# Expert results summed one slot after their scaling, and an edge list loaded during an earlier stage

**Profiler page.** How to read it: one execution, slowest core, us unless ns; L and a number is a source line. 1 busy time by engine, 2 the same in 40 slices (tenths; PEclk the granted TensorE clock), 3 DMA queues, 4 the chain that set the end, 5 groups by cost and what they waited for, 6 DMA issues and landing times. The chain is left out here.

```text
span 1818.7 us, 29529 instructions
## 1 busy us (share of the span) xinstructions
PE 1345.8 (74%) x8706; PEld 947.3 (52%) x8706; DVE 1253.1 (69%) x4027; ACT 716.4 (39%) x1360; POOL 829.4 (46%) x997
## 2 busy tenths in 40 slices
PE   4999200635899999994679999932898787987863
PEld 2667100634455555541467777732676566766751
DVE  5775599678576776753667777676776567667656
ACT  1222000100222222221566667511675575765753
POOL 2110000300655555554667776215777675766720
PEclk9999655557899999997799999965898898988986
DMA  3000200220333433445101110000223223333443
GB/s 103 1 0 0 93 0 0 70 70 3 106 94 98 109 92 104 104 94 136 30 25 34 32 28 23 0 16 6 38 50 84 64 55 105 78 82 89 71 56 144
DMA packets 123244, 108.35 MB, mean 60 GB/s; under 512 B 18347, under 2 KB 108633, under 8 KB 120730
## 3 DMA queue, kind: packets, MB, share of 16 engines
q1 hardware_dynamic: 84158, 65.61, 11.5%
q0 software_dynamic: 19776, 21.83, 8.1%
q10 hardware_dynamic: 19228, 19.91, 3.9%
HBM read 69.94 MB, written 37.36 MB: 59 GB/s over the span
## 5 line engine op out<-in xcount | busy, mean ns | idle before, releaser
L1602 POOL DMA_INDIRECT gat_edge_rows<-src_table,gat_edge_sidx x336 | 342.0, 1018 | 141.7 <-issue 104.0
L519 POOL DMA_INDIRECT mix_xs<-x_table,mix_from_i x152 | 152.7, 1005 | 41.5 <-issue 36.3
L614 ACT ACTIVATE mix_S<-mix_ps 128x512 f32<-128x512 f32 (+1 forms) x109 | 64.9, 596 | 220.5 <-PE mix_ps L557 213.7
L1718 PEld LDWEIGHTS gat_psum_psY<-graph_w,gat_edge_H 128*128 128x128 f32 x1024 | 141.4, 214 | 12.0 <-issue 9.6
L2027 POOL DMA_INDIRECT att_got<-y_table,att_at_i x128 | 123.7, 966 | 39.9 <-issue 39.1
L1718 PE MATMUL gat_psum_psY<-graph_w,gat_edge_H 128*128 128x128 f32 x1024 | 141.5, 298 | 0.0
L515 POOL COPY mix_from_i<-moe_fetched 128x4 int32 (+1 forms) x38 | 48.9, 1288 | 195.9 <-PE mix_psX L545 123.5
L1707 PE MATMUL gat_psum_ps<-all_xnT,graph_w 128*128 128x512 f32 x256 | 126.4, 617 | 3.9 <-ACT gat_edge_H L1629 3.9
L1727 PE MATMUL gat_psum_acc<-gat_edge_spreadv,gat_edge_LO 128*128 128x160 f32 x672 | 119.1, 325 | 8.0 <-DVE gat_sums L1797 5.9
L556 PE MATMUL mix_ps<-mix_xT,mix_w 128*128 128x512 f32 (+1 forms) x218 | 119.8, 631 | 0.7 <-issue 0.7
L565 PE MATMUL mix_acc<-mix_H,mix_w 128*128 128x512 f32 (+1 forms) x216 | 114.4, 611 | 6.3 <-DVE mix_H L646 4.4
(11 more groups left out here) (491 smaller groups left out, 3271.6 us busy)
## 6 DMA issues: line engine op xcount, KB each, us to landing
y_each<-gat_edge_ys SPq DMA_DIRECT2D x64, 256.0 KB
mix_w<-in_w13T ACTq DMA_DIRECT2D x38, 341.0 KB
gat_edge_y_sum<-y_each SPq DMA_DIRECT2D x11, 1024.0 KB, 6.6
y_table<-mix_ys SPq DMA_DIRECT2D x36, 256.0 KB, 2.5
gat_edge_rows<-src_table,gat_edge_sidx POOLq DMA_INDIRECT x336
all_xnT<-y_each SPq DMA_DIRECT2D x5, 1024.0 KB, 6.9
mix_w<-in_w2T ACTq DMA_DIRECT2D x38, 128.0 KB
x_table<-moe_ln_xn SPq DMA_DIRECT2D x16, 256.0 KB, 2.3
```

The costliest lines, as they stand in the source:

```text
L519: pool.indirect_dma_start(out=xs[:, u, c, :], out_offset=None, in_=x_table, in_offset=bass.IndirectOffsetOnAxis(ap=from_i[:, u, c:c + 1], ...
L1602: pool.indirect_dma_start(out=rows[:, u, c, :], out_offset=None, in_=src_table, in_offset=bass.IndirectOffsetOnAxis(ap=sidx[:, u, c:c + 1] ...
L1718: last = mm(psY[:, t * P:(t + 1) * P], H[:, n % 2, c, t * P:(t + 1) * P], w2[:, e * FFN_CUTS + c, :], start=False, stop=(t == GT - 1 and c ...
```

**Timings so far.**

- time, median of 3 runs: 1819.03 us (1818.84 to 1819.06)
- the profiled execution: its own time, its span: 1820.4 us, 1818.7 us
- TensorE busy: 1345.8 us (74%)
- VectorE busy: 1253.1 us (69%)
- GpSimd busy: 829.4 us (46%)
- ScalarE busy: 716.4 us (39%)

**Computes.**

```python
x = x + edge_attention(layernorm(x), adj, src, dst)       # 256 edges
x = x + moe(layernorm(x))                                 # 8 experts, top 2
x = x + masked_attention(layernorm(x), adj)
# last block, M = 32768 nodes in the graph, 8192 of them real rows
h = (x @ W_gat).reshape(M, HEADS, NUM_EXPERTS)
src, dst = edge_index with self loops                      # 2 x 524288 int32
e = leaky_relu(a_src[src] + a_dst[dst]); alpha = segment_softmax(e, dst)
scores = layernorm(segment_sum(h[src] * alpha, dst)).mean(heads)
topk_s, topk_i = top_k(scores, 2); w = softmax(topk_s)
for ei in range(4):
    g = where(topk_i == ei, w, 0).sum(-1)
    out = out + g * (gelu(x @ W1[ei] + b1[ei]) @ W2[ei] + b2[ei])
return x + out
```

**Change tried.** The edge list is loaded by one DMA at the end of the first stage's loads, into the memory of `xnT`, which is now allocated ahead of that stage. In the sweep ScalarE scales a group in the same slot as before; VectorE adds it up at the end of the next slot, and the last group behind the last flush. SyncE's order of stores, loads and outgoing stores is computed by slot. `Slot` computes the same numbers in another form.

```diff
@@ edge_attention_stage, SyncE
                 eng.dma_start(x_rows[:, X_FIRST:], x_in[:, X_FIRST:]).then_inc(s_x, 16)
+                eng.dma_start(lists, A["edge_index"].rearrange("a (p i) -> p a i", p=P).bitcast(F32)).then_inc(s_lists, 16)
@@ edge_keys_stage
-        src, dst = sp.sb("src", [P, LANE], I32), sp.sb("dst", [P, LANE], I32)
-        part, tile = (scratch[:, i * LANE:(i + 1) * LANE].bitcast(I32) for i in range(2))
+        src, dst = (lists[:, i, :].bitcast(I32) for i in range(2))
+        scratch = sp.sb("scratch", [P, 2, LANE], I32)
+        part, tile = (scratch[:, i, :] for i in range(2))
...
-                eng.dma_start(src[:], edges[0]).then_inc(s_load, 16)
-                eng.dma_start(dst[:], edges[1]).then_inc(s_load, 16)
                 eng.dma_start(router[:], A["router_wT"]).then_inc(s_router, 16)
...
-                dve.wait_ge(s_load, 32)
+                dve.wait_ge(s_lists, 16)
@@ the slots of a group
-SUM_SLOTS = (7, 8, 9)
-SUMMED = (WINDOWS - 2) * GROUPS_WINDOW + len(SUM_SLOTS)
+SUM_FIRST = 7
+ALL_SLOTS = WINDOWS * ROUND
+def weigh_at(g):
+    return ROUND * (g // GROUPS_WINDOW + 1) + SUM_FIRST + g % GROUPS_WINDOW
+def fetch_at(g):
+    stored = ROUND * (g // GROUPS_WINDOW + 1)
+    return stored if g < Y_SUMS else max(stored, weigh_at(g - Y_SUMS) + 2)
+SUMMED = sum(weigh_at(g) < ALL_SLOTS for g in range(TILES // GT))
...
-    def group_at(slot, i):
-        if i in SUM_SLOTS and slot.w >= 2:
-            return (slot.w - 2) * GROUPS_WINDOW + SUM_SLOTS.index(i)
-        if i == 0 and slot.w >= 3:
-            return (slot.w - 2) * GROUPS_WINDOW - 1
-        return None
+    def group_at(at):
+        return next((g for g in range(SUMMED) if weigh_at(g) == at), None)
@@ edge_sweep, SyncE
+            def kept_in(i):
+                units = FFN_PLAN[i - 1] if i else ()
+                return [n - 1 for n in units if n > 0] + ([FFN_UNITS - 1] if i == FFN_END else [])
             def load(g):
+                eng.wait_ge(s_based, 1)
+                for b in range(2):
+                    eng.wait_ge(s_stored[b], 16 * ((g // GROUPS_WINDOW + 1) * FFN_UNITS // 2 + 1))
                 if g >= Y_SUMS:
                     eng.wait_ge(s_out[g % Y_SUMS], 16 * (g // Y_SUMS))
...
-            for w in range(1, WINDOWS + 1):
-                first = (w - 2) * GROUPS_WINDOW
-                if w == 2:
-                    eng.wait_ge(s_based, 1)
-                if w >= 2:
-                    for b in range(2):
-                        eng.wait_ge(s_stored[b], 16 * ((w - 1) * FFN_UNITS // 2 + 1))
-                    load(first)
-                    load(first + 1)
-                for n in range(FFN_UNITS):
-                    store(w, n)
-                    if n == 1 and w >= 3:
-                        give(first - 1)
-                    if n == 3 and w >= 2:
-                        load(first + 2)
-                    if n == 11 and w >= 2:
-                        give(first)
-                    if n == 13 and w >= 2:
-                        give(first + 1)
-                        if w < WINDOWS:
-                            load(first + 3)
-                if w >= 2:
-                    give(first + 2)
+            for at in range(ALL_SLOTS + 1):
+                w, i = at // ROUND + 1, at % ROUND
+                for g in range(SUMMED):
+                    if fetch_at(g) == at:
+                        load(g)
+                if at < ALL_SLOTS:
+                    for n in kept_in(i):
+                        store(w, n)
+                g = group_at(at - 1)
+                if g is not None:
+                    give(g)
@@ edge_sweep, ScalarE
-                g = group_at(slot, i)
+                g = group_at(slot.at)
@@ edge_sweep, VectorE
-                g = group_at(slot, i)
+                g = group_at(slot.at - 1)
                 if g is not None:
                     add_group(g)
...
             for i in (ROUND - 2, ROUND - 1):
                 flush(Slot(WINDOWS, i))
+            g = group_at(ALL_SLOTS - 1)
+            if g is not None:
+                add_group(g)
```

More of the change, by code:

```diff
@@ L657, in _, with edge_attention_stage @@
             tally.read(dve)
-def edge_attention_stage(nc, k, X, A, x_rows, x_in, s_x):
+def edge_attention_stage(nc, k, X, A, x_rows, x_in, s_x, lists, s_lists):
     EDGES, HEADS, DH = 256, 4, 32
@@ L1155, in sieve_far, with edge_keys_stage @@
         link.mark(v.memset(x, 0.0))
-def edge_keys_stage(nc, k, A, keys, lo16, hi16, iota16, iota4_16, cell, rounds_of, scratch, tally, until, router, s_router):
+def edge_keys_stage(nc, k, A, keys, lo16, hi16, iota16, iota4_16, cell, rounds_of, lists, s_lists, tally, until, router, s_router):
     with ExitStack() as ctx:
         sp = Space(nc, ctx, "keys", until)
-        src, dst = sp.sb("src", [P, LANE], I32), sp.sb("dst", [P, LANE], I32)
-        part, tile = (scratch[:, i * LANE:(i + 1) * LANE].bitcast(I32) for i in range(2))
+        src, dst = (lists[:, i, :].bitcast(I32) for i in range(2))
+        scratch = sp.sb("scratch", [P, 2, LANE], I32)
+        part, tile = (scratch[:, i, :] for i in range(2))
         live = sp.sb("live", [P, LANE])
@@ L1174, in edge_keys_stage @@
         psF = sp.ps("psF", [P, 512])
-        s_load, s_iota, s_link, s_count, s_most, s_lost, s_all = (sp.sem(n) for n in ("load", "iota", "link", "count", "most", "lost", "all"))
-        edges = A["edge_index"].rearrange("a (p i) -> a p i", p=P)
+        s_iota, s_link, s_count, s_most, s_lost, s_all = (sp.sem(n) for n in ("iota", "link", "count", "most", "lost", "all"))
         with nc.Block() as block:
@@ L1206, in _ @@
                 link.done(v.memset(far[:, FAR_COLS + LANE:], 0.0))
-                dve.wait_ge(s_load, 32)
+                dve.wait_ge(s_lists, 16)
                 blocks, far_key = far[:, FAR_COLS:], far[:, FAR_COLS:FAR_COLS + LANE]
-                link.done(v.tensor_scalar(real[:], dst[:], float(SRC_NODES), None, ALU.is_lt))
-                link.mark(v.scalar_tensor_tensor(live[:], src[:], float(LAST_NODE), real[:], ALU.is_lt, ALU.mult))
-                link.done(v.scalar_tensor_tensor(real[:], dst[:], float(FAR_BIT), real[:], ALU.add, ALU.mult))
+                link.done(v.tensor_scalar(real[:], dst, float(SRC_NODES), None, ALU.is_lt))
+                link.mark(v.scalar_tensor_tensor(live[:], src, float(LAST_NODE), real[:], ALU.is_lt, ALU.mult))
+                link.done(v.scalar_tensor_tensor(real[:], dst, float(FAR_BIT), real[:], ALU.add, ALU.mult))
                 v.tensor_reduce(count[:], live[:].rearrange("p (s i) -> p s i", s=SEGMENTS), AX, ALU.add).then_inc(s_count, 1)
-                link.done(v.scalar_tensor_tensor(far_key, src[:], float(LAST_NODE), real[:], ALU.is_ge, ALU.mult))
+                link.done(v.scalar_tensor_tensor(far_key, src, float(LAST_NODE), real[:], ALU.is_ge, ALU.mult))
                 sieve_far(v, link, blocks, far[:, 0:FAR_COLS], sums)
@@ L1220, in _ @@
                 keys_i = keys[:].bitcast(I32)
[L1221 to L1224, removed]
+                link.done(v.tensor_scalar(part, dst, 2, P - 1, ALU.logical_shift_right, ALU.bitwise_and))
+                link.mark(v.tensor_scalar(tile, dst, 9, 2, ALU.logical_shift_right, ALU.logical_shift_left))
+                link.done(v.tensor_scalar(dst, dst, GT - 1, None, ALU.bitwise_and))
+                link.done(v.tensor_tensor(tile, tile, dst, ALU.bitwise_or))
                 link.mark(v.tensor_scalar(keys_i, tile, TILE_SHIFT, KEY_MARK | TILES - 1 << TILE_SHIFT, ALU.logical_shift_left,
@@ L1227, in _ @@
                 link.done(v.tensor_scalar(part, part, NODE_BITS, None, ALU.logical_shift_left))
-                link.done(v.tensor_tensor(src[:], src[:], part, ALU.bitwise_or))
-                link.done(v.tensor_tensor(keys_i, keys_i, src[:], ALU.bitwise_or))
+                link.done(v.tensor_tensor(src, src, part, ALU.bitwise_or))
+                link.done(v.tensor_tensor(keys_i, keys_i, src, ALU.bitwise_or))
                 link.mark(v.tensor_tensor(keys[:], keys[:], live[:], ALU.mult))
@@ L1346 @@
 PADDED = BEFORE + TILES + SEEN - STEP_TILES
-assert len(FFN_PLAN) == ROUND and ROUND % 2 == 0 and LEAD == 2 and sorted(set(STEP_OF)) == list(range(STEPS_ROUND))
+assert len(FFN_PLAN) == ROUND and LEAD % 2 == 0 and LEAD == 2 and sorted(set(STEP_OF)) == list(range(STEPS_ROUND))
 assert STEP_OF[-2] != STEP_OF[-1] and STEPS_ROUND % 2 == 0 and SEEN == 4 * STEP_TILES and STEPS_ALL < 64
@@ L1357, in __init__, with step_at @@
     def __init__(self, w, i):
+        self.at = ROUND * (w - 1) + i
         self.w, self.i = w, i
[L1359 to L1367, removed]
+        self.count = self.at + LEAD
+        self.u, self.turn = self.count % 2, self.count // 2
+        self.step = self.step_at(self.at)
+        self.bank = self.step % 2
+        self.first, self.last = self.step != self.step_at(self.at - 1), self.step != self.step_at(self.at + 1)
+    @staticmethod
+    def step_at(at):
```

(8 more changed lines are left out.)

**After the run.** Run time went down by 2.3%.

The changed kernel takes 1776.65 us (median of 8 runs, 1775.56 to 1778.62), against 1819.04 us for the kernel before (8 runs): ratio 0.9766, 95% interval 0.9755 to 0.9776. The profiled execution took 1779.45 us, its span is 1777.7 us.

A forecast was written before the change was run, and what follows sets the result against it. The prediction took two independent stretches, each a chain of waits on one engine, with VectorE bounding the edge keys. Its terms summed as 1819 − 11 − 20 + 4 = 1792 us, set at 1793, range 1779 to 1806.

The forecast's parts named there:

- The edge list, −11 us forecast: Start of the edge keys: VectorE's 11.40 us idle wait for the list goes almost whole, first stage unaffected; −11 us.
- The tail, +4 us forecast: Behind the last flush: the last group's additions and store come later, and the next block moves with them; +4 us.
- The sweep, −20 us forecast: Edge sweep's scaling slots: VectorE's wait for ScalarE goes, saving half of TensorE's 41 us loss; GpSimd's waits bound it near 35.
- The way to the other side: SyncE's waits delay ScalarE's copies 3 us in 11 groups, early list delays first stage 11 us; 1825 us; slower 0.02.

**Why the prediction was wrong in size.**

The time moved the way that was forecast, for the reasons that were forecast, but one of the three terms was mis-sized, and the reason given for its size did not hold.

**The main cause of the gain** is that VectorE no longer adds a group up behind ScalarE in the slot in which ScalarE scales it. With that alone undone in the changed kernel it took 1807.45 us instead of 1776.65, so it is worth 30.8 us of the 42.4. The rest is the early load of the edge list: alone in the kernel before, it gave 1808.01 us against 1820.18, 12.2 us less.

**The edge list, −11 us forecast: right.** VectorE had stood 11.40 us until the list landed; after, the list is there 31 us after the start, VectorE's first instruction on it starts 0.52 us after the one before it started, and the time up to the edge sweep fell by 11.2 us. The 4 MB more at the start were to leave the first stage alone, and did: its last addition to `X` starts at 195.46 us, against 196.96 before.

**The tail, +4 us forecast: right.** The last group is added behind the last flush, and the stretch from there to the next block grew from 5.0 to 9.0 us.

**The sweep, −20 us forecast: this term failed.** It measured −33.4 us from the first scores to the last flush. The forecast took half of what TensorE lost in waiting for the one-hots, about 41 us, because the work of ScalarE and VectorE in the scaling slots stays as it was, and named GpSimd's 34.6 us of waiting as the ceiling. No row stood behind the half, and the 41 us were three times the loss in the first stretch; in the third stretch it was 6.8 us and not 13.6. The work did stay. But those slots had not been filled by work. In a slot of 16.6 us ScalarE waited 5.5 us, in pieces of 0.2 to 1.9 us, for the scores from VectorE and for transposes, sums and products from TensorE, most of them late because VectorE was. After, it waits 0.9 us in that slot, which takes 11.4 us. The engine taken to hold the slot at its old length was held up by the same wait. Most of the ceiling was reached: GpSimd's wait for the values fell from 34.6 to 7.2 us.

**What bounds the sweep now.** GpSimd's gathers with their issue fill 433 of 469 us of the sweep after. In most slots they follow each other without a wait, as in this part of its timeline after (start, us, [idle before]):

```profile
1349.15 0.94 POOL L1609 DMA_INDIRECT gat_edge_rows<-src_table,gat_edge_sidx  x1 [0.30 <-issue]
1350.40 0.94 POOL L1609 DMA_INDIRECT gat_edge_rows<-src_table,gat_edge_sidx  x1 [0.30 <-issue]
1351.64 0.94 POOL L1609 DMA_INDIRECT gat_edge_rows<-src_table,gat_edge_sidx  x1 [0.30 <-issue]
```

One gather more per slot made the changed kernel 38.7 us slower, so this row is what the gain ran up against. The Trainium skill ("Perfetto Trace Analysis", What "DMA-bound" means) says that an issuing engine's track that is solid with DMA slices shows the generation of descriptors and not the movement of data. This trace agrees: the DMA engines are busy for a share of only 0.33 from 1300 to 1388 us.

**Wait and work in the chain.** With the wait for ScalarE put back but the additions left a slot later, the kernel took 1795.01 us: 18.4 us of the 30.8 come back with the wait alone. The other 12.4 come from taking the additions out of the chain from ScalarE's scaling to VectorE's next scores; the two last sums in it took 1.4 us, and nine of the eleven groups had waited. The split is no finer than some 4 us: by the profiled executions the sweep is 14.7 us shorter without the wait, and 16.8 us shorter by the place of the additions, which gives some 3 to 4 us back in the tail.

**TensorE's clock** was left out of the forecast, a term put at nothing without a reason. In the two stretches of long slots its granted clock, which has the levels 1.2 and 2.4 GHz, was on the mean 0.82 and 0.75 of full speed before, with waits of 4 to 6 us for one-hots in them, and is 0.88 and 0.94 after (columns: us, busy of PE, PEld, DVE, ACT, POOL, PEclk, DMA share, GB/s). Before:

```profile
1486.00:1523.00 37.00, 26.08 (x188) 23.02 (x188) 23.25 (x75) 20.72 (x38) 16.86 (x17) 0.82 0.29 72
...
1611.00:1650.00 39.00, 27.48 (x188) 24.28 (x188) 23.55 (x77) 21.16 (x38) 18.47 (x18) 0.75 0.29 71
```

After:

```profile
1470.00:1498.00 28.00, 21.53 (x176) 18.64 (x174) 20.79 (x66) 21.02 (x39) 20.27 (x20) 0.88 0.37 91
...
1585.00:1612.00 27.00, 20.21 (x173) 17.32 (x171) 20.79 (x66) 20.68 (x39) 19.96 (x19) 0.94 0.39 95
```

The middle slot of the first stretch can be taken apart, since the run with the wait put back stands between the other two:

| | slot | TensorE's wait for the one-hots | clock over the slot | 16 multiplications behind it |
|---|---|---|---|---|
| additions in the old place | 16.6 | 4.00 | 0.90 | 3.58 |
| a slot later, the wait put back | 13.6 | 2.61 | 1.00 | 1.95 |
| a slot later, no wait | 11.4 | none | 1.00 | 1.95 |

Of its 5.1 us 1.4 are the two sums, about 1.6 the clock and 2.1 the wait at an unchanged clock. This is read from rows that add up; no run changed the clock alone. For the whole kernel the clock's share was not separated. An estimate of its upper bound is what TensorE was less busy with the same 8706 instructions, 1345.8 − 1327.1 = 18.7 us of the 42.4.

**The way to the other side** was that SyncE's new order of stores and loads would hold up ScalarE by 33 us in all. It did not: with the new order and the additions in their old place the kernel took 1807.45 us, as with the early list alone, 1808.01. In the changed kernel SyncE does wait 17.0 us for outgoing stores ahead of its loads, in 8 pieces, but the list of ScalarE's waits in the sweep has none for a store or a load. The forecast's sum for this case, 1825 us, did not follow from its own conditions either: it still took off the 31 us of the list and the sweep that those conditions had eaten up.

**What to carry to other kernels.**

When one engine ends a pipeline slot by waiting for another, and that other's next slot needs the first, their slots no longer overlap; look then at the small waits of all engines in that slot, and at TensorE's granted clock behind its waits, before taking any of their lengths as work. An upper bound for removing such a wait is the waiting time of the engine that sets the pace elsewhere, here GpSimd's 34.6 us; the sweep, whose other slots ran at that engine's pace already, came within 1.2 us of it. Moving the consumer one slot later costs its work once at the end, here 4 us.

**What the runs showed of the hardware.**

The list, loaded as one 4 MB DMA behind 4 MB of `x`, landed 22.5 us after its issue; the same bytes as two DMAs on a quiet queue took 8.3 and 12.9 us. In the first stage no delay shows beside it: VectorE used the result of the two small indirect loads of the adjacency, issued behind it, at 17.90 us against 18.03 before, and began the stage's last addition no later.

TensorE's same 16 multiplications took 3.52 us at a granted clock of 0.56 on the mean, behind a wait of 4.00 us, and 1.95 us at 1.00 in the same slot; behind a wait of 2.61 us, in the run with the wait put back, they took 1.95 us.
